# Building one tile on ScalarE instead of GpSimd, two comparisons with a scalar instead of a table, and new orders of work in a pipelined graph kernel

### What is the reference?

```python
# GCN: three times h = relu(adj @ (h @ W + b)), then h @ Wout + bout, times the node mask
x = layernorm(x + gcn(x, adj, nodemask))
# PNA; h_cat = [x_i, x_j], so h_mod[i, j] = u[i] + v[j], 64 wide
h_mod = h_cat @ W_pre + b_pre
deg   = adj.sum(-1)
s1    = einsum('bnm,bnmd->bnd', adj, h_mod)
mean  = s1 / max(deg, 1)
s2    = einsum('bnm,bnmd->bnd', adj, h_mod * h_mod)
std   = sqrt(relu(s2 / max(deg, 1) - mean * mean) + eps)
mx    = max over j with adj > 0 of h_mod     # -1e9 where a node has no neighbour
mn    = min over j with adj > 0 of h_mod     # +1e9 where a node has no neighbour
m     = [mean, mx, mn, std]
m_all = [m, m * (log(deg + 1) / 4.86), m * (4.86 / max(log(deg + 1), eps))]
x = layernorm(x + [x, m_all] @ W_post + b_post)
```

### What does the change do?

`signed_u` moves from GpSimd, where it is two TENSOR_TENSOR operations of 128x128, to ScalarE, where it is four ACTIVATE operations of 128x64 with the marker as bias and 1 or -1 as scale. Slots 4 and 5 leave `GROUPS`: they were a table comparison each (128x448 and 128x352) and are now a scalar comparison each. All four compute engines get new orders in `opening`, `turn` and `closing`; among other things `combine` of GpSimd works on graph t-5 at the start of the turn in place of t-4 at its end, `turn_perm`, `number` and the second `out_mm` of TensorE come at the end of the turn instead of early in the next one, `slots(…, 5)` moves into the earlier turn, and `degree` of VectorE comes at the end of the turn for graph t-2. The diff shows the lists `turn`; `opening` and `closing` change in the same manner. The lists are those of TensorE, ScalarE, VectorE and GpSimd, in this order.

```diff
     WHOLE = 4
-    GROUPS = ((4, 5), (5, 6), (6, 8), (8, 14))
+    GROUPS = ((6, 8), (8, 14))
...
             def turn(t):
-                if live(t - 2):
-                    out_mm(t - 2, 1)
-                if live(t - 1):
-                    turn_perm(t - 1)
+                if live(t - 3):
+                    sum_neighbours(t - 3)
+                if live(t):
+                    turn_adj(t)
                 if live(t - 4):
-                    slots(t - 4, 5)
                     slots(t - 4, 6)
-                if live(t - 3):
-                    sum_neighbours(t - 3)
-                if live(t):
-                    turn_adj(t)
-                if live(t - 1):
-                    number(t - 1)
+                if live(t - 1):
                     agg1(t - 1)
+                if live(t - 3):
+                    slots(t - 3, 0)
                 if live(t - 4):
                     turn_best(t - 4)
-                if live(t - 3):
-                    slots(t - 3, 0)
+                if live(t):
+                    agg0(t)
+                if live(t - 3):
                     slots(t - 3, 1)
-                if live(t):
-                    agg0(t)
+                if live(t - 1):
+                    msg_2(t - 1)
+                if live(t):
                     rank(t)
-                if live(t - 1):
-                    msg_2(t - 1)
-                if live(t):
-                    count(t)
                 if live(t - 4):
                     turn_ms(t - 4)
                 if live(t - 2):
                     turn_x1(t - 2)
+                if live(t):
+                    count(t)
                 if live(t - 3):
                     slots(t - 3, 2)
                 if live(t - 1):
                     agg2(t - 1)
+                if live(t - 3):
+                    slots(t - 3, 3)
                 if live(t - 2):
                     uv(t - 2)
                 if live(t):
                     h1(t)
                     sum_places(t)
-                if live(t - 3):
-                    slots(t - 3, 3)
                 if live(t - 4):
                     finish(t - 4)
+                if live(t - 3):
+                    slots(t - 3, 4)
+                    slots(t - 3, 5)
                 if live(t - 1):
                     out_mm(t - 1, 0)
-                if live(t - 3):
-                    slots(t - 3, 4)
+                    out_mm(t - 1, 1)
                 if live(t):
                     msg_1(t)
+                    turn_perm(t)
+                    number(t)
 
...
+            def signed_u(b, par=None):
+
+                par = spot(b, 2, par)
+                act.wait_ge(u_copied, b + 1)
+                act.wait_ge(iso_ready, b + 1)
+                act.wait_ge(ms_turned, past(b - 1))
+                for i, sign in ((0, 1.0), (1, -1.0)):
+                    for h in range(NH):
+                        ins = af(um[:, par, h, i * D:(i + 1) * D], us[:, h, :], ACT.Identity,
+                                 bias=isoneg[:, par, h:h + 1], scale=sign)
+                    ins.then_inc(um_ready, 1)
...
+            def turn(t):
+                if live(t - 6):
+                    store(t - 6)
+                if live(t - 1):
+                    relu2(t - 1)
+                if live(t - 4):
+                    copy_best(t - 4)
+                if live(t - 3):
+                    scale_q(t - 3)
+                if live(t - 5):
+                    sd_2(t - 5)
+                if live(t - 3):
+                    scale_u(t - 3)
                 if live(t - 3) and (t - 3) % 2 == 1:
                     log_deg(t - 3, 2, slice(0, 2))
+                if live(t):
+                    copy_ranks(t)
+                if live(t - 2):
+                    copy_x1T(t - 2)
+                if live(t):
+                    copy_agg0(t)
+                if live(t - 4):
+                    copy_msT(t - 4)
+                if live(t - 1):
+                    relu3(t - 1)
+                if live(t - 3):
+                    scale_uc(t - 3)
+                if live(t - 5):
+                    norm2(t - 5)
+                if live(t):
+                    relu1(t)
+                if live(t - 2):
+                    v_parts(t - 2)
+                if live(t - 4):
+                    scale_post(t - 4)
+                if live(t - 3):
+                    std(t - 3)
                 if live(t - 2):
                     high_part(t - 2)
+                    signed_u(t - 2)
+                if live(t):
+                    copy_permT(t)
                 if live(t + 1):
                     copy_adjT(t + 1)
                 if live(t - 1):
                     sd_1(t - 1)
                 if live(t):
                     copy_code(t)
-                if live(t - 3):
-                    copy_best(t - 3)
-
-            def turn(t):
...
+            def turn(t):
+                if live(t - 3):
+                    inverse_degree(t - 3)
+                if live(t - 2):
+                    make_onehots(t - 2, [0, 1])
+                if live(t):
+                    get_mask(t)
+                if live(t - 3):
+                    take_best(t - 3, 0)
+                if live(t - 2):
+                    inverse_sd1(t - 2)
+                if live(t - 4):
+                    best_rest(t - 4)
+                if live(t - 2):
+                    norm1(t - 2)
+                if live(t - 1):
+                    add_bias2(t - 1)
+                if live(t - 3):
+                    take_best(t - 3, 1)
                 if live(t - 2):
                     match_onehots(t - 2, 0)
-                if first(t):
-                    split_bout()
-                if live(t - 1):
-                    stats1(t - 1)
-                if live(t - 2):
-                    match_onehots(t - 2, 2)
-                if first(t - 1):
-                    negate_shift()
+                if live(t):
+                    count(t)
                 if live(t - 3) and (t - 3) % 2 == 1:
                     log_floor(t - 3, 2, slice(0, 2))
+                if live(t - 3):
+                    take_best(t - 3, 2)
+                if live(t - 3) and (t - 3) % 2 == 1:
                     attenuate(t - 3, 2, slice(0, 2))
-                if live(t - 1):
-                    moments1(t - 1)
-                if live(t - 3):
-                    take_best(t - 3, 5)
-                    take_best(t - 3, 6)
-                if live(t):
-                    mark_isolated(t)
-
-            def turn(t):
-                if live(t - 3):
-                    degree(t - 3)
-                if live(t - 5):
-                    moments2(t - 5)
-                if live(t - 2):
-                    match_onehots(t - 2, 3)
-                if live(t):
-                    get_mask(t)
-                if live(t - 2):
-                    inverse_sd1(t - 2)
-                if live(t - 3):
-                    inverse_degree(t - 3)
-                    take_best(t - 3, 0)
                 if live(t - 5):
                     inverse_sd2(t - 5)
+                if live(t - 2):
+                    match_onehots(t - 2, 1)
+                if live(t):
+                    select_keys(t)
+                if live(t - 5):
+                    shift2(t - 5)
+                if live(t - 1):
+                    mark_isolated(t - 1)
+                if live(t - 2):
+                    make_onehots(t - 2, [4, 5])
+                if live(t - 3):
+                    take_best(t - 3, 3)
+                if live(t - 2):
+                    make_onehots(t - 2, [2, 3])
+                if live(t):
+                    find_places(t)
+                    make_perm(t)
+                if live(t - 3):
+                    take_best(t - 3, 4)
+                    take_best(t - 3, 5)
+                if live(t - 1):
+                    add_x(t - 1)
+                if live(t):
+                    add_bias1(t)
+                if live(t - 1):
+                    stats1(t - 1)
+                if live(t - 4):
+                    stats2(t - 4)
+                if live(t - 1):
+                    moments1(t - 1)
+                if live(t - 3):
+                    take_best(t - 3, 6)
+                if live(t - 4):
+                    moments2(t - 4)
+                if live(t - 2):
+                    degree(t - 2)
...
-            def signed_u(b, par=None):
-
-                par = spot(b, 2, par)
-                pool.wait_ge(u_copied, b + 1)
-                pool.wait_ge(iso_ready, b + 1)
-                pool.wait_ge(ms_turned, past(b - 1))
-                iso = isoneg[:, par, :, None].to_broadcast([P, NH, D])
-                g.tensor_tensor(um[:, par, :, 0:D], us[:, :, :], iso, ALU.add).then_inc(um_ready, 1)
-                g.tensor_tensor(um[:, par, :, D:2 * D], iso, us[:, :, :], ALU.subtract).then_inc(um_ready, 1)
...
+            def turn(t):
+                if live(t - 5):
+                    combine(t - 5)
                 if live(t - 3):
```

(234 more changed lines are left out.)

293 lines of the change are left out of this document (70 added, 223 removed).

### Where does the old version spend its time?

One profiled execution on the slowest core, in us unless ns is written; L12 is line 12 of the kernel. 1 busy time (PEld: TensorE's weight loads), 2 busy tenths in 40 slices (PEclk: granted clock), 3 DMA queues, 4 the chain that ended last, 5 costly groups with the idle time before them and its releaser, 6 DMA issues. The chain is left out here.

```text
span 438.1 us, 14473 instructions
## 1 busy us (share of the span) xinstructions
PE 423.8 (97%) x4028; PEld 385.0 (88%) x4028; DVE 403.2 (92%) x1679; ACT 355.9 (81%) x1140; POOL 234.4 (53%) x549
## 2 busy tenths in 40 slices
PE   8999999999999999999999999999999999999881
PEld 6899999999999999999999999999999999998661
DVE  4799999999999999999999999999999999999950
ACT  3668789798888979888897988889798888979672
POOL 4056556555555565655456554655655465656631
PEclk9999999999999999999999999999999999999997
DMA  4211111011111101111110111111011110000000
GB/s 125 79 32 33 32 33 36 17 31 38 37 37 33 37 15 32 38 38 38 31 39 14 32 37 38 40 31 32 20 31 39 39 38 8 7 9 8 9 7 23
DMA packets 28249, 14.20 MB, mean 32 GB/s; under 512 B 19333, under 2 KB 28166, under 8 KB 28166
## 3 DMA queue, kind: packets, MB, share of 16 engines
q1 hardware_dynamic: 18630, 10.80, 8.9%
q10 hardware_dynamic: 9536, 2.42, 2.3%
HBM read 11.12 MB, written 2.10 MB: 30 GB/s over the span
## 5 line engine op out<-in xcount | busy, mean ns | idle before, releaser
L1524 DVE TENSOR_REDUCE best<-pS 128x32 f32<-128x256 f32 (+10 forms) x352 | 152.2, 469 | 4.3 <-PE pS L668 4.2
L667 PE MATMUL pS<-onehot,vhi 128*128 128x252 f16 (+8 forms) x704 | 112.8, 233 | 0.8 <-DVE best L1524 0.7
L668 PE MATMUL pS<-onehot,vlo 128*128 128x252 f16 (+8 forms) x704 | 112.6, 232 | 0.0
L667 PEld LDWEIGHTS pS<-onehot,vhi 128*128 128x128 f16 x704 | 66.5, 97 | 4.4 <-DVE best L1524 1.8
L668 PEld LDWEIGHTS pS<-onehot,vlo 128*128 128x128 f16 x704 | 66.2, 97 | 3.7
L1512 DVE TENSOR_TENSOR onehot<-code,numbers 128x480 f16<-128x480 f16 (+2 forms) x128 | 56.5, 457 | 0.0
L1913 POOL TENSOR_TENSOR ratio<-deg,rdeg 128x2 f32<-128x2 f32 x32 | 6.7, 208 | 58.7 <-DVE rdeg L1543 58.7
L1886 POOL TENSOR_TENSOR vfull<-vv,shift 128x128 f32<-128x128 f32 x32 | 14.6, 456 | 41.7 <-ACT vv L1024 25.0
L645 PE MATMUL pU<-vv,adjT 128*128 128x129 f32 x256 | 35.8, 282 | 0.0
L524 PE MATMUL pG<-adjT,msg 128*128 128x256 f32 x128 | 34.7, 393 | 0.0
L715 PE MATMUL pC<-Wst,msmx 128*128 128x192 f32 x128 | 33.6, 345 | 0.9 <-ACT msmx L1090 0.9
(11 more groups left out here) (176 smaller groups left out, 1373.3 us busy)
## 6 DMA issues: line engine op xcount, KB each, us to landing
adjn<-in_adj_dram SPq DMA_DIRECT2D x32, 256.0 KB, 2.7
xa<-in_x_dram SPq DMA_DIRECT2D x32, 64.0 KB, 2.0
out_dram<-zo ACTq DMA_DIRECT2D x32, 64.0 KB, 1.7
bias<-in_L_gnn_b_dram ACTq DMA_DIRECT2D x2, 64.0 KB, 3.3
Wst<-in_L_gnn_W_post_dram SPq DMA_DIRECT2D x2, 48.0 KB
Wmx<-in_L_gnn_W_post_dram SPq DMA_DIRECT2D x2, 48.0 KB
W1s<-in_L_gnn_W_dram ACTq DMA_DIRECT2D x1, 64.0 KB, 2.8
W2s<-in_L_gnn_W_dram ACTq DMA_DIRECT2D x1, 64.0 KB, 3.3
```

Source lines behind the costliest of these rows:

```text
L667: mm(dst, vhi[:, par, h, :], oh, start=True, stop=False)
L668: ins = mm(dst, vlo[:, par, h, :], oh, start=False, stop=True)
L1524: v.tensor_reduce(best1[:, par, :, c0:c1], pS[bank_of(b, u)][:, at:at + w].rearrange("p (k n c) -> p n c k", n=NH, c=c1 - c0), AX, ALU.max ...
```

### What were the times without the change?

| | |
|---|---|
| median of 3 runs | 440.37 us (439.84 to 440.48) |
| time of the profiled execution | 439.93 us |
| its span in the profile | 438.1 us |
| mean granted TensorE clock | 0.993 of full speed |
| TensorE matmul busy | 423.8 us (97%) |
| VectorE busy | 403.2 us (92%) |
| ScalarE busy | 355.9 us (81%) |
| GpSimd busy | 234.4 us (53%) |

### What did the forecast say?

VectorE was taken as the nearer bound, TensorE close behind. VectorE's limit falls by 0.3 to 0.4 us a turn, 0.16 us of it expected as gain over some 30 turns: 440.4 - 4.8 = 435.6 us, range 429.5 to 441.5.

### Faster or slower?

The edit cost 1.6% of the run time.

The change makes the kernel slower. The median is 447.22 us (446.97 to 447.48, 4 runs) against 440.17 us of the kernel before beside it; the ratio is 1.016, with a 95% interval of 1.0143 to 1.0178. The profiled execution's span is 445.2 us, against 438.1. The granted clock is 0.995.

What follows compares the result with a forecast made beforehand.

Steps and rivals of the forecast that it cites:

- VectorE is the nearer bound, since it is busy 97.5 of 100 us: Steady turns: VectorE, busy 97.5 of every 100 us, is the nearer bound, with TensorE close behind it.
- VectorE saves about 0.3 to 0.4 us a turn: Steady turn: two table comparisons become scalar ones, saving 0.25 to 0.4 us; GpSimd's dropped operations add 0 to 0.1.
- ScalarE takes on 1.04 us and goes to 11.9 us a turn: Steady turn: four added 64-column operations raise ScalarE from 10.85 to 11.9 us, still fitting a turn of 12.3 us.
- TensorE's work is unchanged and its orders only move products between turns: Steady turns: TensorE's new orders only move products between turns, its work unchanged, though it too has little slack.
- The strongest way to a slower kernel is ScalarE, at 443.5 us: Steady turns: ScalarE sets the turn, late copies add 0.1 us each, about 443.5 us; chance of slower 0.19.

Runs made afterwards that it cites:

- the operations alone: Kernel before with signed_u on ScalarE and slots 4 and 5 compared with scalars, TensorE's order untouched: 442.18 us, ratio 1.0043.

### Why was the prediction wrong?

The forecast was 435.6 us, faster; the kernel takes 447.2 us. The main cause of the loss is the new order of TensorE's matmuls. TensorE's stream, packed without a gap, sets the turn of 12.84 us, and the new order puts more fp32 matmuls right behind very short ones, where their loads of weights aren't hidden. A steady turn becomes 13.01 us. The numbers that show it: putting the two output products apart again, nothing else, took the time from 447.2 to 443.4 us, and moving one unit of slot products as well, out from ahead of the u, v product, took it to 440.85; putting the output products together in the otherwise unchanged kernel before took that one from 440.0 to 444.2 us.

Point by point:

- *VectorE is the nearer bound, since it is busy 97.5 of 100 us.* This is the step that failed. With the new operations and TensorE's order as it was, VectorE's share fell from 97.6 to 94.7 and the turn stayed at 12.84 us. The 100% of TensorE's matmuls was set aside as overlapped latency. That share indeed can't tell; the starts of the matmuls can, and they follow one another without a gap in the kernel before. The Trainium skill, "Perfetto Trace Analysis", section "Identifying the Most-Contended Engine", calls matmul busy time no good measure of how near TensorE is to its roofline, and names the share of peak arithmetic (MFU) and the busy share of weight loads instead. By that rule, the trace shows 92.0 of 100 us before, less than VectorE's 97.6, and 90.8 after; it fell in the slower kernel, since the same 11.8 us of loads stand in a longer turn. Here the starts of the matmuls decide, and not that share.
- *VectorE saves about 0.3 to 0.4 us a turn.* Right in size: the busy share times the turn gives 12.53 us before and 12.16 with the operations alone. It was worth nothing, as VectorE was not the limit. (The forecast counted with a turn of 12.7 us; it is 12.84.)
- *ScalarE takes on 1.04 us and goes to 11.9 us a turn.* The four operations cost what was said: 64 of them were busy 16.8 us, 1.05 us for each turn's four. ScalarE's busy time a turn rose by less, from 10.97 us before to 11.77 with the operations alone and 11.86 after. It still fitted in a turn, even in one of 12.77 us.
- *TensorE's work is unchanged and its orders only move products between turns.* This is the second failed step, and it hid the loss: what the order costs TensorE was put at nothing. The instructions are the same, but the turn that they fill is 0.166 us longer; the delays of fp32 products by their loads of weights, most of them behind short products, add up to 456 ns a turn in place of 300. Over 25 turns 0.166 us make 4.2 us. In these 25 turns 4.83 us are lost; most of the rest lies in the first three, which take 13.1 to 13.2 us.
- *The strongest way to a slower kernel is ScalarE, at 443.5 us.* It named the side that came true, with a mechanism that did not: the operations alone, ScalarE's load included, gave 442.2 us against 440.1, with the turn still at 12.84 us. There the extra, some 1.6 us, lay in the last turns, where VectorE waits 2.1 us for the new operations of ScalarE.
- *Not foreseen at all:* the opening. The new order transposes the node mask before TensorE counts the first graph's neighbours, and TensorE waits 1.12 us for that mask's load. The steady turns begin 1.42 us later. With the transposition put back behind the ranks the median fell from 447.2 to 446.6 us, but the profiled spans are equal (445.2 us), so what the mask's place costs is not settled.

What stays open: the 1.4 us of the opening, the 0.8 us of the end, and how the moved operations cost 1.6 us in the old order of the last turns.

The Trainium skill, "TensorE: Matmul & The Clock Gate", section "Back-to-back issue gap", says that the spacing of matmuls in a real stream is set by the loads of weights as well as by the matmuls. By that, the trace agrees: fp32 products lose 77 and 80 ns behind a 34 ns product, and 6 ns behind one of 102 ns.

### What carries over to other kernels?

Before a gain on one engine is priced, look at whether TensorE's matmuls start back to back through the stage; if they do, as here, the stage's time is the sum of their distances from start to start, even with another engine busy 97.6% of the time. When TensorE's list is reordered, put a wide product (here over 100 ns) ahead of every fp32 matmul whose weights have to be loaded, and keep short products (bias rows, counts, narrow one-hot slices) ahead of fp16 ones. A new order of one engine is not to be judged alone: the old TensorE order under the new VectorE list stalled every other turn.

### What did the runs show of the hardware?

- A 128-column fp32 load of weights takes 190 ns in the records against 97 ns for fp16. Two such fp32 loads in a row start at least 108 ns apart, mostly 109 to 112; only those of three transpositions start 57 to 62 ns apart. Behind 34, 38 and 56 ns of matmul an fp32 product lost 77, 70 and 55 ns; behind 102 ns it lost 6.
- The Trainium skill, "TensorE: Matmul & The Clock Gate", section "LDWEIGHTS (loading the stationary operand)", gives the time of a load as its columns / 1.2 ns, an estimate of 107 ns for 128 columns. The trace's fp16 loads, at 97 ns, are near that, and its fp32 loads, at 190 ns, are not; their distance of about 111 ns from one another is.
- A small operation is no small matter for TensorE: two 34 ns bias products, put right ahead of fp32 products, made these lose 157 ns a turn, where they had lost 8 before.
